# Four-layer graph network: first slab in halves, x in fewer DMAs, loads of lanes 64 to 127 moved from ScalarE's queue to GpSimd's

## The diff under test

The loads of lanes 64 to 127 are issued by GpSimd, between its folds; ScalarE issues no DMA at all. The constants, which GpSimd issued, go to SyncE behind slab 1. The first slab comes in 2 halves instead of 4 pieces, and x in 16 DMAs instead of 32, laid out in another order of blocks (`x_block`). The two sides of a slab have semaphores of their own. The self loops are placed by VectorE ahead of the first transpose, not by ScalarE behind its first loads, and the turning of `w1`, the first weights and the first epilogue stand later in the second chunk.

```diff
-LOOPS = 16 * 9
-CONSTANTS = 16 * 9
+SIDE = LOAD // 2
+LOOPS = 16 * SLABS
+CONSTANTS = 16 * 10
+FIRST_WEIGHTS_AT, FIRST_EPILOGUE_AT = 6, (14, 15, 15, 15)
...
         def load_slab(engine, i, quadrants):
             part = slab_part(k, t)
+            side = quadrants[0] // 2
             if i <= HALVED:
                 for h in range(2):
                     half = slice(HALF * h, HALF * (h + 1))
-                    loaded = slab_loaded[i % RAW_RING] if h else half_loaded[i - 1]
-                    if i == 1:
-                        load_x(engine, slab_part(0, 1), 2 * h, quadrants)
-                        load_x(engine, slab_part(0, 1), 2 * h + 1, quadrants)
+                    loaded = slab_loaded[i % RAW_RING][side] if h else half_loaded[i][side]
                     for q in quadrants:
                         engine.dma_start(raw[lanes(q), i % RAW_RING, :, half], adj_slabs[a, s, part, q][:, :, half],
                                          ).then_inc(loaded, 16)
+                    if k == 0:
+                        load_x(engine, part, h, quadrants)
...
-        def load_first(engine, quadrants):
-            for piece in range(PIECES):
-                for q in quadrants:
-                    engine.dma_start(raw[lanes(q), 0, :, columns(piece)], adj_slabs[0, 0, slab_part(0, 0), q][:, :, columns(piece)],
-                                     ).then_inc(piece_loaded[piece], 16)
-                load_x(engine, slab_part(0, 0), piece, quadrants)
...
+        def half_slab(engine, i):
+            for side in range(2):
+                engine.wait_ge(half_loaded[i][side], SIDE)
+
+        def whole_slab(engine, i):
+            if i <= HALVED:
+                half_slab(engine, i)
+            for side in range(2):
+                engine.wait_ge(slab_loaded[i % RAW_RING][side], SIDE * (i // RAW_RING + 1))
...
         def _(sp):
-            load_first(sp, (0, 1))
-            for i in range(1, SLAB_COUNT):
+            for i in range(SLAB_COUNT):
                 if i >= RAW_RING:
                     free_slab(sp, i)
                 load_slab(sp, i, (0, 1))
+                if i == 1:
+                    load_constants()
...
         def _(pool):
+            load(0)
+            load_loops()
             nc.gpsimd.memset(ident[:, :], 0.0).then_inc(zeros_made, 1)
...
-            load_loops()
-            load_constants()
-            fold_slab(0)
-            make_biased(0)
-            fold_slab(1)
-            for c in range(1, CHUNKS):
+            load(1)
+            load(2)
+            for c in range(CHUNKS):
                 fold_slab(SLABS * c)
+                load(SLABS * c + 3)
                 fold_slab(SLABS * c + 1)
                 make_biased(c)
+                load(SLABS * c + 4)
...
+            for i in range(SLABS * CHUNKS + 3, SLABS * CHUNKS * SAGE + 3):
+                load(i)
             for m in range(CHUNKS):
+                if m == 2:
+                    load(SLABS * CHUNKS * SAGE + 3)
                 pool.wait_ge(leaky_done, m + 1)
...
+            for i in range(SLABS * CHUNKS * SAGE + 4, SLAB_COUNT):
+                load(i)
...
         def _(act):
-            load_first(act, (2, 3))
-            load(1)
-            load(2)
-            act.wait_ge(loops_turned, 1)
-            nc.scalar.activation(loop_rows[:, :], sums[:, 0:BLOCKS], ACT.Copy).then_inc(loops_placed, 1)
-            act.wait_ge(w1_turned, 1)
-            nc.scalar.activation(w1_t[:, :, :], own_turned[:, 0:2 * FEATURES].rearrange("p (a b) -> p a b", a=2),
-                                 ACT.Copy).then_inc(w1_placed, 1)
             sum_rows(0, 0)
-            load(3)
             sum_rows(0, 1)
-            load(4)
 
             for c in range(1, CHUNKS):
+                if c == 1:
+                    sum_rows(c, 0)
                 copy_agg(DEGREE, c - 1)
-                load(SLABS * c + 3)
                 copy_degrees(c - 1)
-                sum_rows(c, 0)
+                if c > 1:
+                    sum_rows(c, 0)
+                if c == 2:
+                    place_w1()
                 root(DEGREE, c - 1, (c - 1) % 2)
                 normalize(DEGREE, c - 1)
-                load(SLABS * c + 4)
                 sum_rows(c, 1)
...
         def _(dve):
+            dve.wait_ge(loops_turned, 1)
+            nc.vector.tensor_copy(loop_rows[:, :], sums[:, 0:BLOCKS]).then_inc(loops_placed, 1)
             for layer in (DEGREE, CONCAT, BATCHNORM):
...
         def _(pe):
-            def place():
-                pe.wait_ge(loops_loaded, LOOPS)
+            def place_loops():
                 pe.wait_ge(ident_made, 1)
                 nc.tensor.transpose(rows_turned[:, 0, 0:P], ident[:, :], ident[:, :]).then_inc(ident_placed, 1)
+                pe.wait_ge(loops_loaded, LOOPS)
                 nc.tensor.transpose(sums[:, 0:BLOCKS], loops_raw, ident[0:BLOCKS, 0:BLOCKS]).then_inc(loops_turned, 1)
...
+            place_loops()
             for layer in (DEGREE, CONCAT, BATCHNORM):
```

More of the change, by code:

```diff
@@ L22 @@
 HALF = WIDTH // 2
-PIECES = 4
 HALVED = 4
@@ L45, in pair_blocks @@
     t, i = slab_part(k, n // SLAB_PAIRS), n % SLAB_PAIRS
[L46 to L49, removed]
+    if SLABS * k + n // SLAB_PAIRS <= HALVED:
         h, s = divmod(i, BLOCK_SET)
@@ L53, in pair_blocks, with x_block @@
     return t, [(P * b + QUAD * s, BLOCK_SET * (BLOCK_SET * t + s) + b) for b in (2 * h, 2 * h + 1)]
+def x_block(at):
+    t, s, b = at // (BLOCK_SET * BLOCK_SET), at // BLOCK_SET % BLOCK_SET, at % BLOCK_SET
+    return BLOCK_SET * (BLOCK_SET * t + b) + s
 def gnn_layers(nc, x, adj, w_degree, bias_degree, self_loop, w_concat, bias_concat, w_batch, bias_batch,
@@ L61, in gnn_layers @@
     adj_slabs = adj.rearrange("(a g s r) (t q f) -> a s t q r g f", a=SLABS, g=GROUPS, r=QUAD, t=SLABS, q=QUADRANTS)
-    x_by_columns = x.rearrange("(a q b s j) d -> a b q j s d", a=SLABS, q=QUADRANTS, b=BLOCK_SET, j=QUAD)
+    x_by_half = x.rearrange("(a q h i j) d -> a h q j i d", a=SLABS, q=QUADRANTS, h=2, j=QUAD)
     out_by_chunk = out.rearrange("(a q b s j) d -> a s q j b d", a=SLABS, q=QUADRANTS, b=BLOCK_SET, j=QUAD)
-    loops_by_slab = self_loop.rearrange("(a q b s j) -> a q s b j", a=SLABS, q=QUADRANTS, b=BLOCK_SET, j=QUAD)
+    loops_by_slab = self_loop.rearrange("(a q i j) -> a i q j", a=SLABS, q=QUADRANTS, j=QUAD)
     with ExitStack() as ctx:
@@ L87, in gnn_layers @@
         products = odd[:, :, :].rearrange("p (c b) d -> p c (b d)", c=CHUNKS)
+        x_rows = even[:, :, :].rearrange("p (a h i) d -> p a h i d", a=SLABS, h=2)
         even_t = even[:, :, :].rearrange("p (c b) d -> p c (b d)", c=CHUNKS)
@@ L161, in chunk_blocks, with x_chunk @@
             return slice(BLOCK_SET * c, BLOCK_SET * (c + 1))
+        def x_chunk(c):
+            a, s = divmod(c, BLOCK_SET)
+            return slice(BLOCK_SET * BLOCK_SET * a + s, BLOCK_SET * BLOCK_SET * (a + 1), BLOCK_SET)
         def lanes(q):
@@ L167, in columns @@
             return slice(P * b, P * (b + 1))
[L169 to L172, removed]
+        sides = ("lower", "upper")
+        slab_loaded = [[sem(f"slab_loaded_{i}_{side}") for side in sides] for i in range(RAW_RING)]
+        half_loaded = [[sem(f"half_loaded_{i}_{side}") for side in sides] for i in range(HALVED + 1)]
+        x_loaded = [[[sem(f"x_loaded_{a}_{h}_{side}") for side in sides] for h in range(2)] for a in range(SLABS)]
         loops_loaded, constants_loaded = sem("loops_loaded"), sem("constants_loaded")
@@ L231, in load_slab, with load_x @@
                     engine.dma_start(raw[lanes(q), i % RAW_RING, :, :], adj_slabs[a, s, part, q],
-                                     ).then_inc(slab_loaded[i % RAW_RING], 16)
-        def load_first(engine, quadrants):
-            for piece in range(PIECES):
-                for q in quadrants:
-                    engine.dma_start(raw[lanes(q), 0, :, columns(piece)], adj_slabs[0, 0, slab_part(0, 0), q][:, :, columns(piece)],
-                                     ).then_inc(piece_loaded[piece], 16)
-                load_x(engine, slab_part(0, 0), piece, quadrants)
-        def load_x(engine, a, b, quadrants):
-            for q in quadrants:
[L244 to L254, removed]
+                                     ).then_inc(slab_loaded[i % RAW_RING][side], 16)
+        def load_x(engine, a, h, quadrants):
+            for q in quadrants:
+                engine.dma_start(x_rows[lanes(q), a, h], x_by_half[a, h, q]).then_inc(x_loaded[a][h][quadrants[0] // 2], 16)
+        def half_slab(engine, i):
[6 more added lines that the diff above has]
+                engine.wait_ge(slab_loaded[i % RAW_RING][side], SIDE * (i // RAW_RING + 1))
         @block.sync
@@ L262, in store, with load_constants @@
                     sp.dma_start(out_by_chunk[a, s, q], even[lanes(q), chunk_blocks(c), :]).then_inc(stored, 16)
-            load_first(sp, (0, 1))
-            for i in range(1, SLAB_COUNT):
+            def load_constants():
```

(108 more changed lines are left out.)

## What the kernel has to compute

```python
# adj: 4096 x 4096 f32, x: 4096 x 128 f32, all weights 128 wide; four layers, each residual and normed
inv_deg = 1.0 / (sum(adj, axis=1) + beta)                                    # layer 0 (DEGREE)
x = layernorm(x + inv_deg[:, None] * (adj @ x + beta[:, None] * x) @ kernel + bias)
x = layernorm(x + maximum(concat([x, adj @ x], -1) @ W.T + b, 0))            # layer 1 (CONCAT)
h = adj @ (x @ W) + b                                                        # layer 2 (BATCHNORM)
x = layernorm(x + leaky_relu(gamma * (h - mean) * rsqrt(var + eps) + beta))  #   over all nodes
x = layernorm(x + x @ W_self + adj @ x / clip(sum(adj, axis=1), 1) @ W_neigh)  # layer 3 (SAGE)
```

## The kernel as it stood

| what | before |
|---|---|
| time, median of 3 (lowest to highest) | 1011.74 us (1008.75 to 1013.92) |
| the profiled execution, time / span | 1008.98 us / 1007.2 us |
| TensorE busy over the span | 951.1 us (94%) |
| VectorE / ScalarE / GpSimd busy | 755.8 / 218.3 / 182.4 us |
| HBM read, mean rate over the span | 271.07 MB, 271 GB/s |

### Its profile

One profiled execution on the slowest core, in us unless ns is written; L12 is line 12 of the kernel. 1 busy time (PEld: TensorE's weight loads), 2 busy tenths in 40 slices (PEclk: granted clock), 3 DMA queues, 4 the chain that ended last, 5 costly groups with the idle time before them and its releaser, 6 DMA issues.

```text
span 1007.2 us, 7944 instructions
## 1 busy us (share of the span) xinstructions
PE 951.1 (94%) x2566; PEld 449.7 (45%) x2566; DVE 755.8 (75%) x1123; ACT 218.3 (22%) x806; POOL 182.4 (18%) x111
## 2 busy tenths in 40 slices
PE   3389999999999999999999999999969999999995
PEld 1144444444444555454554444444433444444442
DVE  2278999888987766777667777777778977887771
ACT  0146555655511101111111000000014211101101
POOL 5475677666400000000000000000012000000000
PEclk9789999999999999999999999999989999999998
DMA  9999999999899887888988999999982799999800
GB/s 216 317 319 302 308 306 311 269 311 286 239 356 301 271 296 259 275 250 272 299 252 273 307 301 299 312 306 307 303 263 98 241 354 307 297 291 287 288 0 21
DMA packets 159801, 273.70 MB, mean 272 GB/s; under 512 B 6000, under 2 KB 38800, under 8 KB 159760
## 3 DMA queue, kind: packets, MB, share of 16 engines
q1 hardware_dynamic: 81888, 137.38, 45.2%
q10 hardware_dynamic: 77280, 135.28, 42.8%
q0 software_dynamic: 592, 0.54, 0.2%
HBM read 271.07 MB, written 2.10 MB: 271 GB/s over the span
## 4 chain that ended last, share of the span: by engine, by line
PE 89%; ACTq 5%; ACT 2%; DVE 2%; issue 1%; POOL 0%; POOLq 0%; DVEq 0%
PE agg L703 83%; ACTq L227 3%; PE y L767 2%; ACTq L244 2%; ACT projected L354 1%; ACTq L238 1%; PE y_own L783 1%; PE y L765 1%; PE y_own L734 1%; DVE turned L548 0%; PE rows_turned L775 0%; PE own_turned L723 0%; DVE stats L606 0%; ACT odd L391 0%; DVE newton L620 0%
## 5 line engine op out<-in xcount | busy, mean ns | idle before, releaser
L548 DVE STREAM_TRANSPOSE turned<-raw 128x1024 f32<-128x1024 f32 x512 | 623.6, 1234 | 211.0 <-PE agg L703 179.9
L703 PE MATMUL agg<-turned,odd 128*128 128x512 f32 x1024 | 448.7, 594 | 2.2 <-ACT odd L391 2.2
L703 PEld LDWEIGHTS agg<-turned,odd 128*128 128x128 f32 x1024 | 191.3, 191 | 227.7 <-issue 219.2
L703 PE MATMUL agg<-turned,even 128*128 128x512 f32 x512 | 229.0, 608 | 31.0 <-DVE turned L548 14.8
L703 PE MATMUL agg<-turned,projected 128*128 128x512 f32 x512 | 220.6, 592 | 0.0
L703 PEld LDWEIGHTS agg<-turned,even 128*128 128x128 f32 x512 | 99.1, 196 | 154.5 <-issue 132.3
L314 POOL TENSOR_TENSOR projected<-raw 128x1024 f32<-128x1024 f32 x64 | 149.0, 2362 | 87.1 <-ACT projected L354 72.6
L703 PEld LDWEIGHTS agg<-turned,projected 128*128 128x128 f32 x512 | 97.1, 190 | 120.5 <-issue 120.2
L354 ACT ACTIVATE projected<-projected 128x256 f32<-128x256 f32 x256 | 102.4, 403 | 9.5 <-POOL projected L314 5.1
L342 POOL TENSOR_TENSOR even<-even,normed_t 128x512 f32<-128x512 f32 x8 | 10.1, 1262 | 503.1 <-ACT normed_t L427 503.1
L385 ACT ACTIVATE std<-var_eps 128x4 f32<-128x4 f32 x32 | 6.6, 205 | 212.7 <-DVE var_eps L614 212.5
(11 more groups left out here) (96 smaller groups left out, 313.0 us busy)
## 6 DMA issues: line engine op xcount, KB each, us to landing
raw<-in_adj SPq DMA_DIRECT2D x118, 1024.0 KB, 13.8
raw<-in_adj ACTq DMA_DIRECT2D x118, 1024.0 KB, 15.1
raw<-in_adj SPq DMA_DIRECT2D x16, 512.0 KB, 13.9
raw<-in_adj ACTq DMA_DIRECT2D x16, 512.0 KB, 14.9
raw<-in_adj SPq DMA_DIRECT2D x8, 256.0 KB, 9.8
raw<-in_adj ACTq DMA_DIRECT2D x8, 256.0 KB, 11.8
out<-even SPq DMA_DIRECT2D x32, 64.0 KB, 14.2
even<-in_x SPq DMA_DIRECT2D x16, 64.0 KB, 8.5
```

Source lines behind the costliest of these rows:

```text
L548: done = nc.vector.transpose(turned[:, p % TURNED_RING].rearrange("p b (g r) -> p g b r", g=GROUPS), squares)
L703: last = nc.tensor.matmul(agg[:, k % 2, :], operand_of(layer)[:, at, :], turned[:, p % TURNED_RING, b, :], start=n == 0 and b == 0, stop=n ...
```

## Timing with the edit

Slower: a run takes 6.8% more time than it did.

The changed kernel takes 1080.18 us (median of 4 runs, 1079.01 to 1080.94) against 1011.67 us; the ratio is 1.0678, 95% interval 1.0653 to 1.0703. It is 68.5 us slower where 17 us less were forecast.

The account below looks back on a forecast made before the run. ScalarE's DMA issues were taken to bound the first 80 us, with TensorE mostly busy afterwards. Moving the effective start from 41.7 to about 24 us gains 17 on 1011.67, little taken off: 995 us, range 982 to 1014.

Parts of the forecast that it names:

- the price of the move: GpSimd, per slab: 9.24 us of folds plus issuing two loads; even at four times 0.59 us each, 14 us, within the slab's 14 to 15.
- way to the other side: First layer: issues of 4 us make a slab cost GpSimd about 18 us, not 15; ends near 1032 us; chance of slower 0.16.
- no loss behind 80 us: After 80 us: TensorE busy except about 10 us before the last layer and 10 at the end, which the change leaves.
- a gain of 17 us: First 80 us: TensorE's effective start moves from 41.7 us to about 24, as slabs 1 and 2 come in time.
- ScalarE, not the data, is the limit: First 80 us: ScalarE's DMA issues until 46.2 us delay `loop_rows` to 47.5, and those until 72.6 the first weights to 73.3.
- nearly four slabs: Start: DMA had brought 16.55 MB by 60 us, read as nearly four slabs, so data was not the limit.
- as forecast (20 to 24): Start: self loops behind slab 0 and half of x, about 5 MB at 240 to 280 GB/s, arrive at 20 to 24 us.
- the low clock: Low clock of 30 to 80 us: should go too with the change; nothing was taken off the gain for it.
- The limit by TensorE in SAGE: Last layer: TensorE is busy apart from about 10 us before it and 10 at the end; the change leaves this.

## Looking back

### Why the prediction was wrong

**Main cause.** Moving half of the loads from ScalarE's hardware queue to GpSimd's software queue lowered what the DMA engines bring. With the loads put back on ScalarE's queue, and the rest of the change kept, the kernel took 1009.28 us (0.9979 of before, interval 0.995 to 1.0008) instead of 1080.18. With both queues busy the engines take as many packets from each, 263 and 256 in 5 us, but the software queue's packets hold 4 KB and SyncE's 2 KB, so GpSimd's half of a slab lands in 15.3 us and SyncE's in 26.6; then SyncE's queue runs alone, at 210 GB/s. A kernel with all loads of the later layers on SyncE moved 213, which confirms that rate.

From 600 to 700 us, within BATCHNORM, the mixed pair brought 269 to 272 GB/s where two hardware queues brought 304 to 309, and over the whole run VectorE waited 249.1 us for slabs against 29.0. With SyncE's share of a slab cut to a third, so that both queues end together, they brought 298 in that stretch; that kernel lost time elsewhere and took 1092.36 us or more, so the uneven ends are shown as the cause for BATCHNORM and not for the other stages. The mean of the mixed pair is no fixed rate either: in SAGE it was 283 GB/s (880 to 1000 us), enough for its chunks of 29.2 us, and why it was higher there is not shown.

The Trainium skill, "DMA: Bandwidth & Descriptors", section "Queues, rings and completion order", says that each DMA engine takes turns between its queues packet by packet. This trace agrees, with 263 packets against 256. The Trainium skill, "DMA: Bandwidth & Descriptors", section "Issuing engines are not separate DMA queues", says that issuing from several engines only saves the time to start a transfer. Here a single hardware queue brought 213 GB/s and two brought 304 to 309, so the measurement decides.

**Only GpSimd's issue time was priced, not the queue behind it: the step that failed.** The prediction put the price of the move at up to 14 us of GpSimd a slab, folds included, and took the transfers as unchanged. The price by issue was even lower than feared: 0.65 us for a load, and 9.3 us of folds. The prediction's way to the other side, that issues of 4 us make GpSimd the limit and the time ends near 1032 us, named the right direction for the wrong reason. The rows that could have warned were on the page before: two hardware queues with 45.2% and 42.8% of the engines' time, and busy tenths of mostly 9 in the DMA line. DMA had little slack, and the change altered how it is shared. The prediction booked no loss behind 80 us, yet of a lag of 71.9 us at the last copy of `agg` (1067.6 us against 995.7) only 18.0 were there at the first (90.7 against 72.7); the rest came later, in the first three layers.

**The start: a gain of 17 us was forecast, and it was not there even without the software queue.** The prediction said that ScalarE, not the data, is the limit in the first 80 us, because `loop_rows` is late and the first weights wait for ScalarE's issues. With the loads back on ScalarE and `loop_rows` placed early on VectorE, `loop_rows` came at 13.9 us instead of 47.5 and the wait of 14.5 us for it was gone; the first weights waited 2.0 us for ScalarE instead of 4.0. TensorE still worked only 46.5 of the first 80 us (45.05 before). The second chunk was copied at 99.8 us against 102.2, and at the end of the layer that was gone too, 305.3 against 303.1. A slab waited for took its place: VectorE's first step on slab 2 began at 61.3 us, after 12.1 us of waiting for the load. SyncE had issued its half of that slab only from 42.1 us on, behind the constants, which the change puts on its queue (32.6 to 42.1 us). By 60 us 15.13 MB had come, against 16.55 before. The prediction read 16.55 MB as nearly four slabs, but 2.1 MB of x and 0.5 MB of constants are in it; the 13.9 left are 3.3 slabs of 4.19 MB. So the long waits of TensorE hid that data was a limit close behind them. ScalarE sat in issues until 44.0 us in this kernel too; what the start gives with ScalarE free of issues and both queues hardware ones, no run shows.

In the changed kernel itself the self loops came at 22.8 us, as forecast (20 to 24), behind slab 0 on GpSimd's queue. The rest of the start failed: its first copy of `agg` came 18.0 us later than before instead of about 17 earlier, and the low clock, which the prediction let go, stayed (a granted clock of 0.76 of full speed in the mean from 40 to 60 us and 0.83 from 80 to 100). By 60 us it had moved 13.71 MB, 8.72 by GpSimd's queue and 4.99 by SyncE's. The first slab's half on SyncE's queue was later: from 26 to 40 us the DMA view of the changed kernel shows the software queue with 2.85 MB and SyncE with 0.67, in 827 packets each. With half rows of 1 KB, and x in rows of 0.5 KB, SyncE's packets are smaller still, and its share fell to a fifth. The second half of slab 0 was turned from 36.9 us.

**What is not separated.** In the first layer VectorE's sums of the degrees took 31.3 us in 8 instructions, one of them from 160.32 to 169.4 us, while GpSimd made four folds in a row from 160.10 to 169.35; before, most of these sums took 0.12 us. Before, GpSimd's folds waited 72.6 us in all for ScalarE, and now 9.0. With the loads back on ScalarE the long sums were gone (median 0.14 us). How much of the first layer's loss is theirs and how much is late data was not tried apart; from the first to the last copy the layer took 15.2 us longer. In the later layers GpSimd has no folds, and there the kernel before, with GpSimd's loads from the second layer on alone, lost 22.2 us by the queue. The first chunks of CONCAT and of BATCHNORM took 8.6 and 6.6 us longer in the changed kernel than before. With GpSimd's loads from the second layer on alone BATCHNORM's took no longer than before (37.6 us against 37.7); why is not shown.

**What held.** The limit by TensorE in SAGE: 204.7 us before and 205.1 after from its first copy to its last.

### What to carry to other kernels

Moving loads to another engine's queue changes how the DMA engines are shared, not only who issues: look at packets, bytes and landing times of each queue, and price the pair. Two queues that carry halves of the same tile should bring them at the same rate, since the tile waits for the slower half; here packets of 4 KB beside packets of 2 KB made the rates unequal, and no run tried a software and a hardware queue with packets of one size. When a long wait is to be removed, count what else arrives by then, all of the bytes, before its length is booked as a gain.

### What the runs showed of the hardware that was not expected

- One hardware queue with rows of 2 KB kept all 16 engines busy (106.4% share) and moved 213 GB/s from 600 to 700 us; two such queues moved 304 to 309 in that stretch and 344 in 8 us of it; a software and a hardware queue moved 298 to 303 while both had work.
- The software queue's packets were 4 KB with rows of 2 KB in memory, two rows in one, and while both queues had work as many of its packets went as of the hardware queue's: 263 and 256 in 5 us, 827 and 827 in 14.
- A VectorE addition of 128x4 elements stood for 9.1 us while GpSimd ran four tensor operations back to back, and ended with them.
